# Slot index by one-hot matmuls, and stores, weights and constants on other queues and in other forms, in a transformer layer between two mixture-of-experts layers

**Profile.** The page is one execution under the profiler, slowest core; times in us unless marked ns, Lnnn a source line. Parts: engine busy times, 40 slices in busy tenths (PEclk is TensorE's granted clock), DMA queues, the critical chain, the costliest instruction groups (busy, mean ns, idle before and its releaser), DMA issues.

```text
span 2942.8 us, 33727 instructions; the slowest of 8 cores (2872.1 to 2942.8 us)
## 1 busy us (share of the span) xinstructions
PE 2172.3 (74%) x11108; PEld 1069.8 (36%) x11108; DVE 778.0 (26%) x1193; ACT 781.1 (27%) x855; POOL 617.5 (21%) x878
## 2 busy tenths in 40 slices
PE   4958859599362673666677999999995888989661
PEld 4724425244121331222233444444442443534220
DVE  3311113101124143555553030302032221310114
ACT  2304302112022442455543212122210441212010
POOL 3154301111154110010011111101015330202145
PEclk9979979799695786777799989898987998999886
DMA  9966865869988589999351928273434674658788
GB/s 207 176 113 199 196 124 185 145 234 208 280 290 214 108 103 111 115 112 127 59 86 35 159 61 126 69 118 83 110 115 151 194 230 163 201 194 291 236 278 309
DMA packets 240735, 479.27 MB, mean 163 GB/s; under 512 B 16992, under 2 KB 125856, under 8 KB 236224
## 3 DMA queue, kind: packets, MB, share of 16 engines
q0 software_dynamic: 172736, 303.03, 51.9%
q1 hardware_dynamic: 67840, 174.09, 17.9%
HBM read 481.42 MB, written 174.12 MB: 223 GB/s over the span
## 4 chain that ended last, share of the span: by engine, by line
PE 56%; DMA 17%; issue 9%; DVE 7%; ACT 4%; POOL 3%; SPq 2%; another core or an unknown queue 1%; DVEq 1%; ACTq 0%; POOLq 0%
PE PS L360 13%; PE PS L505 8%; PE PS L316 7%; PE PS L493 7%; DMA hss<-hq 5%; PE PS L301 4%; PE PS L392 4%; DMA st<-hss 3%; DMA xg<-xns,smap 3%; PE PK L258 3%; PE PS L429 2%; PE PS L381 2%; DMA xps<-xq 2%; SPq L1301 2%; DVE kf L763 2%
## 5 line engine op out<-in xcount | busy, mean ns | idle before, releaser
L360 PE MATMUL PS<-whole,st 128*128 x1872 | 429.9, 388 | 127.6 <-DMA st<-hss 98.6
L360 PEld LDWEIGHTS PS<-whole,st 128*128 128x128 bf16 x1872 | 185.0, 100 | 355.8 <-issue 160.4
L301 PE MATMUL PS<-yT,ws 128*128 128x512 bf16 x1024 | 238.7, 396 | 84.7 <-ACT rl L853 81.7
L316 PE MATMUL PS<-ws,hT 128*128 128x512 bf16 x1024 | 236.3, 389 | 55.4 <-issue 55.2
L505 PE MATMUL PS<-mw,hM 128*128 128x512 bf16 x1024 | 240.5, 399 | 0.0
L493 PE MATMUL PS<-yT,mw 128*128 128x512 bf16 x1024 | 235.6, 395 | 6.0 <-DMA mw<-w1T 4.8
L893 ACT COPY ob<-PS 128x1024 f32<-128x1024 f32 x80 | 79.3, 991 | 436.9 <-PE PS L360 363.6
L301 PEld LDWEIGHTS PS<-yT,ws 128*128 128x128 bf16 x1024 | 103.3, 102 | 214.5 <-issue 106.3
L316 PEld LDWEIGHTS PS<-ws,hT 128*128 128x128 bf16 x1024 | 101.0, 99 | 188.9 <-issue 74.4
L1079 POOL DMA_DIRECT2D os<-ob x80 | 58.0, 726 | 507.8 <-ACT ob L893 502.4
L360 PE MATMUL PS<-whole,xp 128*128 x624 | 157.8, 398 | 9.0 <-issue 8.8
(11 more groups left out here) (155 smaller groups left out, 2582.5 us busy)
## 6 DMA issues: line engine op xcount, KB each, us to landing
st<-hss SPq DMA_DIRECT2D x76, 512.0 KB
os<-ob POOLq DMA_DIRECT2D x76, 512.0 KB
mw<-w1T POOLq DMA_DIRECT2D x32, 1024.0 KB, 9.8
whole<-wbs POOLq DMA_DIRECT2D x32, 1024.0 KB
xss<-xp SPq DMA_DIRECT2D x38, 512.0 KB
hss<-hq POOLq DMA_DIRECT2D x76, 256.0 KB
st<-xss SPq DMA_DIRECT2D x38, 512.0 KB
whole<-w1all POOLq DMA_DIRECT2D x16, 1024.0 KB
```

What stands on the lines that cost most here:

```text
L301: mm = pe.matmul(ps[:, hs(half)], ws1[F][:, kk, cs(fc)], yT[:, kk, ts(b)], start=(kk == 0), stop=(kk == 7))
L316: mm = pe.matmul(ps[:, hs(half)], hT[:, fc, cs(q)], ws2[F][:, fc, hs(half)], start=(fc == 0), stop=(fc == 15))
L360: mm = pe.matmul(ps[:, hs(half)], src[:, half, cs(kk)], whole[:, bass.ds(v - wa, 1024)].bitcast(BF16), start=(kk == 0), stop=(kk == 7))
```

**Starting point.**

- time, median of 3 runs (lowest, highest): 2929.66 us (2919.83 to 3003.45)
- profiled execution: time, span of the slowest core: 2944.4 us, 2942.8 us
- spans of the 8 cores: 2872.1 to 2942.8 us
- TensorE matmul busy: 2172.3 us (74%)
- VectorE, ScalarE, GpSimd busy: 778.0, 781.1, 617.5 us
- GpSimd's DMA queue: packets, MB, share of 16 engines: 172736, 303.03, 51.9%
- SyncE's DMA queue: packets, MB, share of 16 engines: 67840, 174.09, 17.9%
- chain that ended last: PE 56%, DMA 17%, issue 9%, DVE 7%

**Computes.**

```python
def ffn(x):                                  # mixture of experts, run first and last
    probs = softmax(x @ w_router.T)
    weight, idx = top_k(probs, 2); weight /= weight.sum(-1)
    # each token to its two experts of eight: square(relu(x @ w1[e].T)) @ w2[e].T
    shared = square(relu(x @ ws1.T)) @ ws2.T # 2048 hidden features, all tokens
    return shared + sum_k(weight_k * expert_k(x))
def attn(x):                                 # 16 heads of 64, 256 features each
    q, k, v = split(x @ w_qkv.T)
    qf, kf = elu(q @ proj) + 1, elu(k @ proj) + 1
    a = (qf @ (kf.T @ v)) / (qf @ sum(kf))
    x = layernorm(x + a @ w_out.T + b_out) * gamma + beta
    return layernorm(x + gelu(x @ w1.T + b1) @ w2.T + b2) * gamma + beta
x = x + 0.5 * ffn(layernorm(x))
x = x + attn(layernorm(x))
x = x + 0.5 * ffn(layernorm(x))
```

**Modification.**

- The slot map: positions are compared with constant rows to one-hot matrices `ohs` (slot within tile) and `oht` (tile, times token number); 32 small matmuls give `smap`. The scatter, its DRAM table and its read are gone.
- `store_h` and `store_o` go from GpSimd's to SyncE's queue; slot pairs get five buffers in place of four; `X` is loaded two tiles per step of pass 3.
- Weights come from the host in an order in which each partition reads one contiguous run.
- Of the narrowing copies at most two are under way; GpSimd waits for the one before the last. They are spread over a longer stretch.
- The first layer norm waits for three constants only; the others are loaded later, `gam` after the first mixture layer.
- Columns 0 to 511 of `x1` and of the output are stored by GpSimd while part 0 is combined, the others by SyncE.

```diff
+        def index(F, r):                                   # tensor
+            pe.wait_ge(*at("oht", (F, r)))
+            for j in range(16):
+                mm = pe.matmul(PK[1][:, 0:78], ohs[:, j, :], oht[:, j, :], start=(r == 0 and j == 0),
+                               stop=(r == 1 and j == 15))
+            mm.then_inc(*up("map_mm", (F, r)))
...
+        def index(F, r):                                   # vector
...
+            v.tensor_tensor(oht[:, :, 0:39], tiles, hf[:].unsqueeze(2).to_broadcast([128, 16, 39]), ALU.is_equal).then_inc(
+                *up("route", ("eq", (F, r))))
+            v.tensor_tensor(ohs[:], lanes, lf[:].unsqueeze(2).to_broadcast([128, 16, 128]), ALU.is_equal)
...
         def narrow(n):
-            if n < 4:
-                src, dst = kp(d_w1all[8 + n] if n < 2 else d_w2all[6 + n]), k1024(d_sb[n])
-            else:
-                p, e = divmod(n - 4, 8)
-                src, dst = kp((d_w1all if p < 2 else d_w2all)[e][:, hs(p % 2)]), k512(d_wb[p, e])
-            g.dma_start(out=dst, in_=src).then_inc(*up("narrow", "all", 16))
+            if n >= 2:
+                g.wait_ge(*at(f"narrow{n % 2}", n - 2))
+            src, dst = (d_wsh[n], d_sb[n]) if n < 4 else (d_wexp[(n - 4) // 8, (n - 4) % 8], d_wb[(n - 4) // 8, (n - 4) % 8])
+            g.dma_start(out=dst, in_=src).then_inc(*up(f"narrow{n % 2}", n, 16))
...
         def experts(F, p, lo, hi):
-            src = d_w1all if p < 2 else d_w2all
             for e in range(lo, hi):
                 dst = whole[:, ro[F] + 8192 * e:ro[F] + 8192 * e + 8192].bitcast(BF16)
-                g.dma_start(out=k512(dst), in_=k512(d_wb[p, e]) if F else kp(src[e][:, hs(p % 2)])).then_inc(
-                    *up("ring_in", (F, p, e), 16))
+                g.dma_start(out=dst, in_=(d_wb if F else d_wexp)[p, e]).then_inc(*up("ring_in", (F, p, e), 16))
...
-            scatter(F)
-            for i in range(4):
+            g.wait_ge(*at("smap", F))
+            for i in range(39):
                 gather(F, i)
-            for u in range(20):
-                for i in (2 * u + 4, 2 * u + 5):
-                    if i < 39:
-                        gather(F, i)
-                if u:
-                    store_h(F, 0, u - 1)
-            g.wait_ge(*at("p_mm", (F, 0, 19)))
-            experts(F, 1, 0, 8)
-            store_h(F, 0, 19)
...
+            for p in range(3):
+                g.wait_ge(*at("p_mm", (F, p, 19)))
+                experts(F, p + 1, 0, 8)
             stored(F, 2)
             g.wait_ge(*at("f2_mm", (F, 3, 3)))
-            for u in range(20):
-                store_o(F, 3, u)
-                if u < 16:
-                    fetch(F, 0, u)
+            for j in range(16):
+                fetch(F, 0, j)
+            for j in range(8, 16):
+                half_out(F, j)
             stored(F, 3)
...
-            for n in range(4 * i, 4 * i + 4):
+            for n in range(3 * i + 1, 3 * i + 4):
                 narrow(n)
...
+            for p in range(1, 4):                          # sync
                 fill(F, p)
+                for u in range(1 if p == 1 else 2, 5):
+                    pair(F, p, u)
+                for u in range(20):
+                    if u < 15:
+                        pair(F, p, u + 5)
+                    if p == 1 and u:
+                        store_h(F, 1, u - 1)
+                    if p > 1:
+                        store_o(F, p, u)
+                    if p == 3 and u < 8:
+                        load_x(F, 2 * u)
+                        load_x(F, 2 * u + 1)
```

More of the change, by code:

```diff
@@ L139, in build_once @@
     hT = at_("hT", [128, 16, TAU], BF16, offset=wb)
[L140 removed]
+    hq = [at_(f"hq{i}", [128, 2, 512], BF16, offset=wb + (8192, 10240, 24576)[i]) for i in range(3)]
     ob = [at_(f"ob{i}", [128, 2, 512], F32, offset=wb + 4096 * i) for i in range(3)]
     xg = [at_(f"xg{i}", [128, D], BF16, offset=wb + (28672, 30720, 12288, 14336)[i]) for i in range(4)]
[L143 to L144 removed]
+    xp = [at_(f"xp{i}", [128, 2, D], BF16, offset=wb + (0, 4096, 20480)[i]) for i in range(3)]
+    st1 = [at_(f"st1_{i}", [128, 2, D], BF16, offset=wb + (28672, 20480, 0, 4096, 12288)[i]) for i in range(5)]
+    st2 = [at_(f"st2_{i}", [128, 2, D], BF16, offset=wb + (28672, 16384, 20480, 24576, 12288)[i]) for i in range(5)]
+    ohs = at_("ohs", [128, NTILE, 128], BF16, offset=wb + 28672)
     rl = [at_(f"rl{i}", [128, 2, TAU], BF16, offset=wb + 16384 + 2048 * i) for i in range(2)]
@@ L186, in build_once @@
     gam = nc.alloc_sbuf_tensor("gam", [128, 2 * D], BF16)
+    oht = at_("oht", [128, NTILE, 78], BF16, offset=nc.lookup_mloc(gam).addr)
     bias4 = nc.alloc_sbuf_tensor("bias4", [128, 512], BF16)
-    bst = [nc.alloc_sbuf_tensor(f"bst{i}", [128, 4, 2, 6], F32) for i in range(2)]
+    bst = [nc.alloc_sbuf_tensor(f"bst{i}", [128, 4, 2, 6], F32) for i in range(4)]
     mvt = [nc.alloc_sbuf_tensor(f"mvt{i}", [128, 4, 2], F32) for i in range(2)]
@@ L207, in build_once @@
     pos = [nc.alloc_sbuf_tensor(f"pos{i}", [128, 16], I32) for i in range(2)]
-    mpos = [nc.alloc_sbuf_tensor(f"mpos{i}", [128, 16], I32) for i in range(2)]
     hi, lo = (nc.alloc_sbuf_tensor(n, [128, 16], I32) for n in ("hi", "lo"))
-    tid = nc.alloc_sbuf_tensor("tid", [128, 16], I32)
+    hf, lf = (nc.alloc_sbuf_tensor(n, [128, 16], F32) for n in ("hf", "lf"))
     smap = nc.alloc_sbuf_tensor("smap", [128, 39], I32)
+    smf = nc.alloc_sbuf_tensor("smf", [128, 39], F32)
     PS = [nc.alloc_psum_tensor(f"PS{i}", [128, 1024], F32) for i in range(3)]
@@ L285, in fill @@
             for g in range(8):
-                if b == 0 and g == 4:
-                    if F == 1:
+                if b == 0 and F == 0:
+                    if g == 2:
+                        prefix(0)
+                    elif g == 6:
+                        index(0, 0)
+                if b == 0 and F == 1:
+                    if g == 4:
                         turn32(1, 15)
-                    else:
-                        prefix(0)
-                if b == 0 and g == 5 and F == 1:
-                    router(1, 15)
+                    elif g == 5:
+                        router(1, 15)
                 ps = bank(pe, ("f1", F, b, g))
@@ L310, in fill @@
             for q in range(4):
+                if b == 0 and q == (2 if F else 0):
+                    if F:
+                        index(1, 0)
+                    else:
+                        index(0, 1)
+                if b == 0 and F == 1 and q == 3:
+                    index(1, 1)
                 ps = bank(pe, ("f2", F, b, q))
@@ L533, in stats @@
             for k, src in enumerate(srcs):
-                for half in range(2):
-                    v.bn_stats(bst[n % 2][:, k, half, :], src[:, hs(half)]).then_inc(*up("bn", (n, k, half)))
+                for half in range(0 if tag != "L1" else 1, 2):
+                    v.bn_stats(bst[n % 4][:, k, half, :], src[:, hs(half)]).then_inc(*up("bn", (n, k, half)))
             if n >= 2:
@@ L557, in vector @@
         k128 = rk[:, 128:256].rearrange("p (a b) -> p a b", b=16)
-        iota = rk[0:1, 256:576].rearrange("p (a b) -> p a b", b=8)
+        iota = rk[0:1, 256:296].unsqueeze(2).to_broadcast([1, 40, 8])
+        lanes = rk[:, 296:424].unsqueeze(1).to_broadcast([128, 16, 128])
+        tiles = rk[:, 256:295].unsqueeze(1).to_broadcast([128, 16, 39])
+        first = rk[:, 128:144].unsqueeze(2).to_broadcast([128, 16, 39])
         def choose(F, r):
@@ L651, in fill @@
                     v.wait_ge(*at("mo_mm", 15))
[L652 to L656, removed]
+                if b == 1 and g in (0, 2):
+                    v.wait_ge(*at(f"xs_out{g // 2}", (F, 18 + g // 2)))
+                if b in (1, 2) and g in (4, 5):
+                    v.wait_ge(*at(f"pst{g - 4}", (F, b - 1, 14 + g)))
+                if b == 3 and g in (0, 2, 4):
+                    v.wait_ge(*at(f"pst{g // 2}", (F, 2, (18, 19, 17)[g // 2])))
                 r = rl[g % 2][:]
                 v.tensor_tensor(hT[:, 2 * g:2 * g + 2, :], r, r, ALU.mult).then_inc(*up("sq", (F, b, g)))
-                if b == 0 and (F, g) in ((0, 4), (1, 7)):
-                    places(F)
+                if b == 0 and F == 0:
+                    if g == 2:
+                        places(0)
+                        index(0, 0)
+                    elif g == 6:
+                        index(0, 1)
+                    elif g == 7:
+                        slots(0)
+                if b == 0 and F == 1 and g == 7:
+                    places(1)
+                    index(1, 0)
                 if b == 0 and F == 1 and g == 3:
@@ L671, in fill @@
                     *up(*R.free(k, "xq_add", (F, j))))
+                if b == 0 and F == 1:
+                    if q == 1:
+                        index(1, 1)
+                    elif q == 2:
+                        slots(1)
         def squares(F, p):
@@ L679, in squares @@
                         v.wait_ge(*at(f"pst{(u - 1) % 3}", (F, p, u - 4)))
```

(117 more changed lines are left out.)

150 lines of the change are left out of this document (75 added, 75 removed).

**Predicted.** The prediction took no single engine as the bound, but TensorE's waits on transfers. Six savings, 50 + 40 + 70 + 12 + 30 + 15 = 217 us, taken from 2930 gave 2713 us, range 2620 to 2800.

**Effect.** New time over old: 0.9449, so faster.

| | before | after |
|---|---|---|
| median time | 2926.62 us (4 runs); 2923.58 us without the one of 3003.45 us | 2762.07 us (4 runs, 2755.63 to 2773.08) |
| ratio, 95% interval | | 0.9449 (0.9406 to 0.9492) |
| profiled execution: time, span | 2944.4 us, 2942.8 us | 2755.6 us, 2753.9 us |
| TensorE matmul busy | 2172.3 us | 2166.9 us |
| GpSimd's queue: packets, MB, share | 172736, 303.03, 51.9% | 48336, 249.90, 45.3% |

So the kernel became 161.5 us faster (2923.58 to 2762.07), 5.5%. TensorE does the same work; what shrank is the time in which it waits.

The account below looks back on a forecast made before the run.

Parts of the forecast that it names:

- Slot map: Before the first sorted pass, both layers: one-hot matmuls remove 32 scatters; 35 us each, less 10 each for compares, 50 us.
- First sorted pass without stores among the gathers: First sorted pass, 122 us for 104.82 of TensorE work: gathers alone on their queue save 20 us per layer, 40.
- The small store behind 8 MB of expert weights: TensorE waits 47.88 and 22.95 us for a queued store, twice per layer, some 140 us; half counted, 70.
- The halving: Only 70 of some 140 us counted for the stores behind expert weights, since the weights must land anyway.
- Constants out of the first stage: Start: constants hold the first stage for 22.90 us, of which loads of x still need some; 12 us saved.
- Last pass: Last pass of each mixture layer: spread X loads and half stores done early save 15 us per layer, 30.
- Larger weight runs and paced narrowing: Heads: both changes act against the 37.31 us wait there; 15 us saved.
- The strongest slower way: Heads: paced narrowing delays GpSimd's constants, 37.31 us wait at seven more pairs, 261 us, 2974 us; slower by over 2%: 0.02.

**Why the prediction was right, and where it was not.**

The prediction was faster, 2713 us, range 2620 to 2800 us; measured were 2762 us. It added six savings to 217 us; the time fell by 161.5 us. The main cause of the outcome is that TensorE's waits behind GpSimd's DMA queue are gone. With the stores alone put back on that queue the kernel took 2815.56 us, 53 more; with the scatters of the slot map alone put back it took 2800.0 us, 38 more; with the weights alone back in short rows 2787.11 us, 25 more. With stores and weights both put back it took 2848.76 us, 87 more. By the ratio to the kernel before, run beside each, these costs are 43, 33, 12 and 70 us, each open by some 15 to 20 us, so that of the weights alone is not clear of noise. If stores with weights and the slot map add up, undoing has shown 103 (by the ratio) to 125 us (by the plain times) of the 161.5. The stages' means over the cores, which add up to 174.5 us in the two profiled executions, judge the terms:

- Slot map, predicted 50 us: the stages gained 17.1 and 30.1 us, 47.2 in all. Size right, reason half right. The prediction said that TensorE gets instructions late beside the scatters and then waits for the map. TensorE was slow beside the scatters on some cores only, and no run shows that late instructions were why. In the kernel before, the stage was some 9 us longer on the four slowed cores than on the others in either layer; with the scatters put back it was about as long on all. What ended last was GpSimd's chain: 32 scatters (0.96 us each, 40 us with their gaps), the landing of the last one (18.73 us in the first layer, 2.13 us in the second) and the read of the table.
- First sorted pass without stores among the gathers, predicted 40 us: 14.5 + 15.8 = 30.3 us. Putting the stores back made it 20.4 and 15.4 us longer, so the mechanism is shown.
- The small store behind 8 MB of expert weights, predicted at half of 140 us, 70: fills and passes 1 and 2 gained 49.3 + 25.4 = 74.7 us. That the size fits is in part luck. The halving was right for its reason in the first layer: a new wait for residual tiles, loaded while the expert weights fill the DMA engines, shows as 30.44 us and 25.60 us in the chain, and pass 1 grew from 83.6 to 93.0 us. In the second layer the reason fails: there the last fill, also beside expert loads, took 55.30 us for 55.30 us of TensorE work already before the change. (The 91 us that the prediction read as the first layer's last fill hold 19 us of the pass behind it; that fill took 71.30 us for 55.43 of work.) And the stores account for only part: put back alone they cost 25.2 us there in the first layer and 2.1 in the second, and with the weights put back too 31.5 and 3.4 us. The other 40 us came from parts that the prediction did not price. In the second layer the traces show one of them: VectorE asks for the last stores at step 4 and 5 of a fill in place of 2, as their buffers lie elsewhere. With the stores put back, the last one landed 32.8 us after the fill's start against 29.6 us in the kernel before, but TensorE stood for it 1.36 us against 7.14, kept clock 1.00 against 0.92, and the fill took 57.2 us against 65.5. The other candidate is a fifth buffer for slot pairs (in the second layer pass 2 took 75.3 us before, and 69.0 with stores and weights both put back); that is argued, not shown, and no run undid either alone.
- Constants out of the first stage, predicted 12 us: 17.0 us. No run undid this part alone.
- Last pass, predicted 30 us: it lost 17.7 and 7.6 us, the fill ahead of it and the stretch behind gave 8.1 + 8.2 + 5.9, and the sum is -3 us. This is the step that failed, and 33 of the 42 us by which the stages fell short of the sum. The prediction took spread X loads and early half stores as removed waits. But the pass's length follows its bytes at a nearly fixed rate: in the first layer, mean over the cores, 35.4 MB took 114.2 us before and 41.3 MB took 132.0 us after, at 310 and 313 GB/s; in the second 35.8 MB took 115.2 us and 40.2 MB took 122.8 us, at 312 and 328 GB/s. With the half stores moved out to the end the pass became 13.7 and 10.4 us shorter, and the kernel took 2736.43 us, 26 fewer (31 by the ratio). With the X loads in one burst it took 2768.7 us, no difference by the ratio. So the change put 4.2 MB per layer into the one stage that had no room, out of one that had: given these bytes back, the stretch behind grew by only 1.4 and 2.5 us.
- Larger weight runs and paced narrowing, priced at 15 us for the 37 us wait in the heads: that wait is still there, 33.99 us against 37.59 on TensorE, and values, heads and MLP together gained 8.4 us. The weight runs were worth 12 to 25 us, most of it elsewhere. The pacing was not tried alone.

The strongest slower way, GpSimd standing at the paced copies so that the 37 us wait comes at seven more head pairs, happened in small: the chain runs through GpSimd's waits for two of the copies (49.65 and 18.27 us), and it issued that pair's constants at 1009.4 us, 4 us before TensorE stood for them, and they landed 37.58 us later. But it came once, not eight times, and the heads took 456.3 us against 460.0 (mean of the cores, to the first matmul of the output projection).

The last pass of the kernel ran at 285 to 342 GB/s on the cores of all runs. The Trainium skill, HBM Reference, Specifications (TRN2), gives about 358 GB/s for each core while both cores of a pair stream. By that figure too the pass would be near its bound.

**What to carry to other kernels.**

Price a stage by which wait ends last and also by its bytes: before moving transfers into a stage, multiply its span by its GB/s, and where that rate is already the kernel's highest, count the moved bytes as added time. A small transfer whose end gates an engine does not belong behind a large one in the same queue; but it can also be taken off the path by asking for it later. Where a part of a change alters buffer places, read what each engine waits for at the new places: here that was worth some 8 us in a fill of the second layer, and no run has measured it for the whole. And judge a small cost by the ratio to a kernel run beside it: plain times here were off by 8 to 15 us.

**What the runs showed of the hardware.**

- The form of the weight transfers mattered little here. With the same 249.90 MB on GpSimd's queue, 48336 packets held the 16 engines 45.3% of 2753.9 us and 155600 packets 50.8% of 2780.9 us: a third of the packets, 12% less engine time.
- The clock of TensorE followed its waits: in the kernel after it was granted 0.68 on average in a stretch of 28.20 us with 15.79 us of work, between its levels of 1.2 and 2.4 GHz, and 1.00, the upper level, in the 64.30 us that follow, which are all work.
- The last pass moved 35 to 41 MB of loads, stores and row gathers at 285 to 342 GB/s on every core of every run, with all 8 cores at work.
- One indirect scatter of 128 elements of 4 bytes held GpSimd 0.96 us, and 1.26 us with its gap.
- While scatters of 4-byte elements ran, TensorE's matmuls came 1.2 to 4.1 us apart (2.9 in the stretch below), in place of 0.2, with nothing to wait for that the profile shows, on three or four of the eight cores. From the chain of the kernel before, second layer:

```profile
2252.43 0.59 PE PS L316
2253.01 2.33 issue
2255.34 0.58 PE PS L316
2255.92 2.33 issue
```

With one-hot matmuls in place of the scatters no core shows it: the same product takes 29 to 33 us on all eight. The Trainium skill, Runtime: NRT & Kernel Launch, Instruction fetch mechanics, says that crossing from one block of instructions to the next is mostly hidden. The traces speak against late fetches as well: in none of the slow stretches of the kernel before, two on each of four cores, did a packet of the instruction queues move. From 2242 to 2281 us the DMA engines of this core moved only this (queue, packets, MB, share of 16 engines):

```profile
q0 software_dynamic: 929, 0.56, 6.5%
q1 hardware_dynamic: 144, 0.52, 4.4%
```

What slowed TensorE stays open.
